# A fused two-layer transformer kernel: in the latent attention, the normalising of the probabilities moves from ScalarE to GpSimd, the pipeline is one step deeper, and there are four query buffers

## The chip, the cores and the metric

The kernel runs on one core of a Trainium2 chip. The metric is the device time of one launch in microseconds (us), the median of the timed runs. The engines are named as in the profile: PE (TensorE; PEld is its weight load), DVE (VectorE), ACT (ScalarE), POOL (GpSimd) and SP (SyncE, which issues the loads).

## The reference

Two layers are computed one after the other: a multi-head latent attention, a mixture of experts with a shared expert, a second attention, and a ternary feed-forward network. The change touches the first of them alone. Cut to what matters (B=4 batches of S=256 tokens, H=16 heads):

```python
q = rmsnorm(hidden @ q_a_w.T, q_a_ln_w) @ q_b_w.T          # 16 heads of 128 (nope) + 64 (rope)
ckv, k_pe_raw = ckv_full[..., :64], ckv_full[..., 64:]
kv = rmsnorm(ckv, kv_a_ln_w) @ kv_b_w.T
q_pe = q_pe * cos + rotate_half(q_pe) * sin
k_pe = k_pe * cos + rotate_half(k_pe) * sin
scores = einsum('bhqd,bhkd->bhqk', query, key_s) * SCALE
scores = where(causal, scores, -inf)
probs = softmax(scores)
attn = einsum('bhqk,bhkd->bhqd', probs, v)
out = attn.transpose(0, 2, 1, 3).reshape(B, S, H * VD) @ o_w.T
```

## The kernel before

`latent_attention` works in the latent space of 64 numbers: the key and value weights are folded into the query and output weights, so a head needs no keys or values of its own. To keep float32 accuracy every matrix operand is split into a high and a low part in the fp32r type (`wqh`/`wql`, `qh`/`ql`, `pth`/`ptl`, `cxh`/`cxl`, `wvh`/`wvl`), and a product is three matmuls (`three`, L182 to L184). The high part is a cast, mostly on ACT, the low part is the source minus the high part.

The 16 heads are 8 pairs p. A **unit** u is one head of one batch: 64 units, 8 to a pair. Each engine runs its own program, written as one loop over **steps**. In step s, before the change:

- PE: `scores(s)` (6 matmuls), `output(s-4)` (6), `turn(s-2)` (3 transposes of the probabilities), `context(s-3)` (4), then a piece of `aux`.
- DVE: `mask(s-1)` (L683, L686: the scores out of PSUM, scaled, masked, with their minimum), `aux_fold_lo` and `aux_scale`, `add_out` in each second step (L700), `invert(s-1)` (L693: reciprocal of the sums), `probs_lo(s-2)` (L710), `context_lo(s-3)` (L705).
- ACT: `norm(s-2)` (L779, L780: the exponentials times the reciprocals), `rotary_hi`, `fold_hi`, `queries_hi`, `exp(s-1)` (L770, L772), `probs_hi(s-2)` (L786), `context_hi(s-3)` (L791).

Everything waits on counting semaphores, and an engine works strictly in the order of its program: what waits holds up all that stands behind it. Most tiles of a unit have two buffers, taken by the parity of u.

**The queries of the next pair** are made beside this, by `aux(n)`, n = step + 7, i = n mod 8, in steps that belong to the pair before. i=0 folds the key weights (128x256 out, split by L807 on ACT and L737 on DVE), i=1 the value and output weights (128x512, L812 and L741), i = 2, 3, 5, 6 make four query pieces a = 4p to 4p+3 of 128x512 each (5 matmuls). A piece goes: PE, then DVE `aux_scale` (L724 into `st`, L726 into `qt`), then two DMAs on SP's queue that swap the halves (`bt<-st`), then POOL adds `bt` to `qt` (L871), then ACT casts it into `qh` (L821, `queries_hi`), then POOL makes `ql` (L874). `scores` of a unit waits for `ql` of its piece. `qt` has two buffers. SP also loads the packed weights `pk` of the next pair into their only buffer, once this pair's have been used; ACT's `rotary_hi` (L798) waits for that load. DVE further carries ten small parts of the routing (`Routing.part`, L447 to L480) in steps -3 to 6, and POOL issues 16 scatters of token rows (L889) and subtracts early parts of the expert weights (L882, after ACT's cast L828).

POOL has no loop over steps before the change. Its program is a loop over pairs and pieces: add, low part, add, low part, with `rotary_lo` (L855) and the rest between.

The second attention of the same program (L1651 to L1835) is built alike, and there POOL already normalises the probabilities, one `tensor_mul` of 128x384 (L1835).

## Time and profile before

| what | value |
|---|---|
| median of 3 runs | 715.75 us (711.67 to 718.3) |
| the profiled execution | 708.97 us, of which the span of the core is 707.2 us |
| PE busy over the span | 588.8 us (83%) |
| DVE busy | 494.1 us (70%) |
| ACT busy | 446.3 us (63%) |
| POOL busy | 362.2 us (51%) |
| latent attention, first mask to last `add_out` | 59.90 to 285.35 us |

A busy share is over the whole program, of which the latent attention is about a third. A step of it can be told in the trace by its mask on DVE (L683), of which there are 64, one for each unit.

### The profile page before, as it was taken

What the parts mean: (1) busy time and instruction counts of PE and PEld (TensorE: products, weight loads), DVE (VectorE), ACT (ScalarE), POOL (GpSimd) and SP (SyncE); (2) the same over time, 40 slices, a digit from 0 to 9 for tenths busy, and PEclk for the clock granted to TensorE, in tenths of its full rate; (3) what the DMA queues carried; (4) which work ended last, traced back from release to release, by engine and by line L of the source; (5) the groups of instructions that cost most, each with busy time, mean ns of one, the idle gap of its engine ahead of it and who ended that gap; (6) DMA issues with size and microseconds to landing.
All of it is one profiled execution on the core that took longest, in us unless ns stands there. A gap on an engine that the chain in (4) does not pass through costs nothing. (4 is left out here: it accounts for less than half of the span.)

```text
span 707.2 us, 13179 instructions
## 1 busy us (share of the span) xinstructions
PE 588.8 (83%) x3766; PEld 521.3 (74%) x3766; DVE 494.1 (70%) x1549; ACT 446.3 (63%) x1240; POOL 362.2 (51%) x309
## 2 busy tenths in 40 slices
PE   3666799999999987699799878689768978889896
PEld 3545698888888886488688667587646878778886
DVE  5765977877778775596456557939465734899995
ACT  3625688888787887585355445424145942899895
POOL 0315245454654660064567666516275874675753
PEclk9878999999999999899899999999989998999999
DMA  8143224223223122446666841101019970033000
GB/s 297 60 140 116 68 94 132 84 89 122 97 79 94 32 66 92 145 125 183 228 196 218 289 137 46 45 9 37 16 72 233 119 129 0 3 45 61 16 17 16
DMA packets 45878, 71.56 MB, mean 101 GB/s; under 512 B 4336, under 2 KB 34928, under 8 KB 45296
## 3 DMA queue, kind: packets, MB, share of 16 engines
q1 hardware_dynamic: 44272, 66.53, 33.0%
q0 software_dynamic: 1536, 4.20, 1.9%
q8 instruction: 32, 0.52, 0.3%
q14 instruction: 38, 0.31, 0.2%
HBM read 51.04 MB, written 15.47 MB: 94 GB/s over the span
## 5 line engine op out<-in xcount | busy, mean ns | idle before, releaser
L1293 POOL TENSOR_TENSOR rw2l<-raw,rw2h 128x1024 fp32r<-128x1024 f32 x23 | 58.1, 2524 | 77.2 <-ACT rw2h L1212 77.2
L1835 POOL TENSOR_TENSOR pn<-ex,rs 128x384 f32<-128x384 f32 x64 | 52.9, 828 | 43.1 <-DVE rs L1769 43.1
L871 POOL TENSOR_TENSOR qt<-qt,bt 64x512 f32<-64x512 f32 x32 | 41.2, 1287 | 52.8 <-DMA bt<-st 51.4
L874 POOL TENSOR_TENSOR ql<-qt,qh 128x512 fp32r<-128x512 f32 x32 | 41.2, 1287 | 50.4 <-ACT qh L821 50.4
L182 PE MATMUL o_ps<-wvh,cxh 128*128 128x256 f32 x128 | 40.7, 318 | 22.0 <-DVE cxl L705 21.7
L182 PEld LDWEIGHTS o_ps<-wvh,cxh 128*128 128x128 f32 x128 | 24.2, 189 | 30.7 <-DVE cxl L705 30.7
L1212 ACT CAST rw2h<-raw 128x1024 fp32r<-128x1024 f32 x23 | 24.1, 1050 | 34.0 <-PE rd_ps L184 23.9
L710 DVE TENSOR_TENSOR ptl<-t_ps,pth 128x384 fp32r<-128x384 f32 x64 | 35.6, 556 | 11.7 <-ACT pth L786 10.3
L1720 ACT ACTIVATE ex<-sm,nm 128x256 f32<-128x256 f32 x64 | 32.9, 513 | 16.6 <-DVE nm L1764 16.2
L1660 PE MATMUL t_ps<-ident,pn 128*128 128x128 f32 x192 | 32.9, 281 | 9.9 <-DVE ptl L1774 8.6
L770 ACT ACTIVATE sm<-sm,least 128x128 f32<-128x128 f32 x64 | 25.7, 402 | 20.9 <-DVE least L686 20.5
L1774 DVE TENSOR_TENSOR ptl<-t_ps,pth 128x384 fp32r<-128x384 f32 x64 | 35.5, 555 | 1.8 <-ACT pth L1729 1.5
L184 PE MATMUL o_ps<-wvh,cxl 128*128 128x256 f32 x128 | 36.5, 285 | 0.0
L183 PE MATMUL o_ps<-wvl,cxh 128*128 128x256 f32 x128 | 36.3, 283 | 0.0
L1729 ACT CAST pth<-t_ps 128x384 fp32r<-128x384 f32 x64 | 30.6, 478 | 6.7 <-PE t_ps L1660 4.5
L1674 PE MATMUL c_ps<-pth,vz 128*128 128x256 f32 (+1 forms) x128 | 34.6, 293 | 0.0
L182 PE MATMUL rd_ps<-rw2h,ath 128*128 128x256 f32 x92 | 26.9, 293 | 8.3 <-DVE y L1265 7.4
L693 DVE RECIPROCAL rs<-sums 128x2 f32<-128x2 f32 x64 | 10.1, 158 | 33.6 <-ACT sm L772 33.6
L786 ACT CAST pth<-t_ps 128x384 fp32r<-128x384 f32 x64 | 29.6, 462 | 6.3 <-PE t_ps L634 6.3
L634 PE MATMUL t_ps<-ident,pn 128*128 128x128 f32 x192 | 32.4, 278 | 1.2 <-ACT pn L780 1.1
L1660 PEld LDWEIGHTS t_ps<-ident,pn 128*128 128x128 f32 x192 | 20.9, 141 | 16.4 <-issue 15.7
L1480 POOL DMA_INDIRECT gy<-expert_results,rows x16 | 16.6, 1038 | 31.5 <-DVE XR L1437 27.8
(327 smaller groups left out, 2499.6 us busy)
## 6 DMA issues: line engine op xcount, KB each, us to landing
raw<-in_w SPq DMA_DIRECT2D x23, 512.0 KB, 3.9
raw<-in_w SPq DMA_DIRECT2D x8, 1024.0 KB, 5.2
...
```

Source lines behind the costliest of these rows:

```text
L182: nc.tensor.matmul(out, wh, xh, start=start, stop=False, skip_group_check=True)
L183: nc.tensor.matmul(out, wh, xl, start=False, stop=False, skip_group_check=True)
L184: return nc.tensor.matmul(out, wl, xh, start=False, stop=stop, skip_group_check=True)
L710: nc.vector.tensor_sub(ptl[u % 2][:], t_ps[u % 2][:, 0:3 * P], pth[u % 2][:]).then_inc(pt_lo, 1)
L871: nc.gpsimd.tensor_add(qt[a % 2][rows, :], qt[a % 2][rows, :], bt[b % 2][rows, :]).then_inc(q_added, 1)
L874: nc.gpsimd.tensor_sub(ql[p % 2][:, j, c * CH:(c + 1) * CH], qt[a % 2][:], qh[p % 2][:, j, c * CH:(c + 1) * CH]).then_inc(q_lo, 1)
L1293: nc.gpsimd.tensor_sub(w2l[i % 3][:], raw2[i % 3][:], w2h[i % 2][:]).then_inc(w2_lo, 1)
L1660: mm = nc.tensor.transpose(t_ps[u % 2][:, i * P:(i + 1) * P], pn[u % 3][:, part * P:(part + 1) * P], L.ident[:])
L1674: mm = nc.tensor.matmul(c_ps[g % 2][:, k * P:S], v, part[u % 3][:, k * S:S + k * P], start=(h % 4 == 0 and k == 0 and i == 0), stop=(h % 4 ...
L1720: nc.scalar.activation(ex[i][:, 0:S], sm[u % 2][:, 0:S], ACT.Exp, bias=nm[i][:, 0:1], accum_out=sums[i][:, 0:1])
L1774: nc.vector.tensor_sub(ptl[u % 3][:], t_ps[u % 2][:, 0:LIVE], pth[u % 3][:]).then_inc(pt_lo, 1)
L1835: nc.gpsimd.tensor_mul(pn[u % 3][:].rearrange("p (i c) -> p i c", c=P), ex[u % 4][:, 0:LIVE].rearrange("p (i c) -> p i c", c=P), rs[u % 4] ...
```

## The change

1. `norm` leaves ACT. It becomes one `tensor_mul` on POOL, `pn = ex * rs`, over 128x384. Since `rs` is broadcast in three blocks of 128, DVE's `invert` writes a third column with a second, 128x1 reciprocal.
2. `norm(s-2)` stays in step s, but `turn` and `probs` become those of unit s-3, `context` that of s-4, `output` that of s-5: the pipeline is one step deeper, and the loop has one step more.
3. POOL's program runs over steps as the others do: `norm`, `rotate` (the add of piece i = step+4 mod 8), `queries_lo` (i = step+3 mod 8), then `rotary_lo`, `early` or the scatters in a step of their own.
4. `qt` has four buffers instead of two, and takes the room of `st`; DVE waits for the low part of piece a-4, no more for that of a-2. `wvh` and `wvl` go from three buffers to two. The folding of the value weights moves from i=1 to i=4. SP waits with a swap for the add of piece a-2 instead of a-4.
5. On ACT `exp(s-1)` now comes first in a step, ahead of `rotary_hi`, `fold_hi` and `queries_hi`; `queries_hi` and `rotary_hi` come one step later than before.

The diff, cut to its core:

```diff
@@ -495,11 +495,11 @@
         spare = (E - SPARE) * KD * 2 * INTER
         wqh = [L.within(f"wqh{i}", [P, 2, 2 * P], F32R, spare + 4 * P * i) for i in range(2)]
         wql = [L.within(f"wql{i}", [P, 2, 2 * P], F32R, spare + 4 * P * (2 + i)) for i in range(2)]
-        qt = [L.within(f"qt{i}", [P, CH], F32, spare + 16 * P + CH * i) for i in range(2)]
-
-        st = [L.within(f"st{i}", [P, CH], F32, spare + 16 * P + CH * (2 + i)) for i in range(2)]
-        wvh = [L.sb(f"wvh{i}", [P, 2, D], F32R, ctx=ctx) for i in range(3)]
-        wvl = [L.sb(f"wvl{i}", [P, 2, D], F32R, ctx=ctx) for i in range(3)]
+        qt = [L.within(f"qt{i}", [P, CH], F32, spare + 16 * P + CH * i) for i in range(4)]
+
+        st = [L.sb(f"st{i}", [P, CH], ctx=ctx) for i in range(2)]
+        wvh = [L.sb(f"wvh{i}", [P, 2, D], F32R, ctx=ctx) for i in range(2)]
+        wvl = [L.sb(f"wvl{i}", [P, 2, D], F32R, ctx=ctx) for i in range(2)]
...
         PIECE = {2: (0, 0), 3: (0, 1), 5: (1, 0), 6: (1, 1)}
+        TURN = {0: 0, 2: 1, 3: 2, 4: 3, 5: 4, 6: 5}
         swapped = [sem("swapped0"), sem("swapped1")]
-        STEPS = range(-LEAD, U + 5)
+        STEPS = range(-LEAD, U + 6)
...
                         sp.wait_ge(scaled, a + 1)
-                        wait(sp, q_added, a - 3)
+                        wait(sp, q_added, a - 1)
...
                 for step in STEPS:
                     if 0 <= step < U:
                         scores(step)
+                    if 0 <= step - 5 < U:
+                        output(step - 5)
+                    if 0 <= step - 3 < U:
+                        turn(step - 3)
                     if 0 <= step - 4 < U:
-                        output(step - 4)
-                    if 0 <= step - 2 < U:
-                        turn(step - 2)
-                    if 0 <= step - 3 < U:
-                        context(step - 3)
+                        context(step - 4)
                     if 0 <= step + LEAD < NAUX:
                         aux(step + LEAD)
...
                 def invert(u):
                     dve.wait_ge(exped, u + 1)
                     wait(dve, normed, u - 1)
-                    nc.vector.reciprocal(rs[u % 2][:], sums[u % 2][:]).then_inc(inverted, 1)
+                    nc.vector.reciprocal(rs[u % 2][:, 0:2], sums[u % 2][:])
+                    nc.vector.reciprocal(rs[u % 2][:, 2:3], sums[u % 2][:, 1:2]).then_inc(inverted, 1)
...
-                    wait(dve, q_lo, a - 1)
-                    nc.vector.tensor_mul(qt[a % 2][:].rearrange("p (b s) -> p b s", b=2), src, tab).then_inc(scaled, 1)
+                    wait(dve, q_lo, a - 3)
+                    nc.vector.tensor_mul(qt[a % 4][:].rearrange("p (b s) -> p b s", b=2), src, tab).then_inc(scaled, 1)
...
-                    if 0 <= step - 4 < U and step % 2:
-                        add_out((step - 4) // 2)
+                    if 0 <= step - 5 < U and step % 2 == 0:
+                        add_out((step - 5) // 2)
                     if 0 <= step - 1 < U:
                         invert(step - 1)
-                    if 0 <= step - 2 < U:
-                        probs_lo(step - 2)
                     if 0 <= step - 3 < U:
-                        context_lo(step - 3)
+                        probs_lo(step - 3)
+                    if 0 <= step - 4 < U:
+                        context_lo(step - 4)
...
-                def norm(u):
-                    act.wait_ge(inverted, u + 1)
-                    wait(act, turned, u - 1)
-                    i = u % 2
-                    nc.scalar.activation(pn[i][:, 0:P], ex[i][:, 0:P], ACT.Copy, scale=rs[i][:, 0:1])
-                    nc.scalar.activation(pn[i][:, P:3 * P], ex[i][:, P:3 * P], ACT.Copy,
-                                         scale=rs[i][:, 1:2]).then_inc(normed, 1)
-
...
                 for step in STEPS:
-                    if step % 8 == 1 and 3 <= step // 8 < 3 + 2 * EARLY:
+                    if step % 8 == 3 and 3 <= step // 8 < 3 + 2 * EARLY:
                         expert_hi((step // 8 - 3) // 2, (step // 8 - 3) % 2)
-                    if 0 <= step - 2 < U:
-                        norm(step - 2)
-                    if (step + LEAD) % AUX == 6 and (step + LEAD) // AUX + 1 < PAIRS:
+                    if 0 <= step - 1 < U:
+                        exp(step - 1)
+                    if (step + LEAD) % AUX == 7 and (step + LEAD) // AUX + 1 < PAIRS:
                         rotary_hi((step + LEAD) // AUX + 1)
                     if 0 <= step + LEAD - 1 < NAUX:
                         fold_hi(step + LEAD - 1)
-                    if 0 <= step + LEAD - 3 < NAUX:
-                        queries_hi(step + LEAD - 3)
-                    if 0 <= step - 1 < U:
-                        exp(step - 1)
-                    if 0 <= step - 2 < U:
-                        probs_hi(step - 2)
+                    if 0 <= step + LEAD - 4 < NAUX:
+                        queries_hi(step + LEAD - 4)
                     if 0 <= step - 3 < U:
-                        context_hi(step - 3)
+                        probs_hi(step - 3)
+                    if 0 <= step - 4 < U:
+                        context_hi(step - 4)
...
+                def norm(u):
+                    pool.wait_ge(inverted, u + 1)
+                    wait(pool, turned, u - 1)
+                    nc.gpsimd.tensor_mul(pn[u % 2][:].rearrange("p (i c) -> p i c", c=P),
+                                         ex[u % 2][:].rearrange("p (i c) -> p i c", c=P),
+                                         rs[u % 2][:].unsqueeze(2).broadcast_to([P, 3, P])).then_inc(normed, 1)
+
+                def rotate(n):
+
+                    p, i = n // AUX, n % AUX
+                    c, j = PIECE[i]
+                    a, b, rows = 4 * p + 2 * c + j, 2 * p + c, rope_rows(j)
+                    wait(pool, L.scattered, 16 * issued)
+                    pool.wait_ge(swapped[j], 16 * 2 * (b + 1))
+                    nc.gpsimd.tensor_add(qt[a % 4][rows, :], qt[a % 4][rows, :], bt[b % 2][rows, :]).then_inc(q_added, 1)
+                    pool.wait_ge(q_added, a + 1)
+
+                def queries_lo(n):
+                    p, i = n // AUX, n % AUX
+                    c, j = PIECE[i]
+                    a = 4 * p + 2 * c + j
+                    pool.wait_ge(q_hi, a + 1)
+                    wait(pool, scored, 8 * (p - 1))
+                    nc.gpsimd.tensor_sub(ql[p % 2][:, j, c * CH:(c + 1) * CH], qt[a % 4][:],
+                                         qh[p % 2][:, j, c * CH:(c + 1) * CH]).then_inc(q_lo, 1)
+                    pool.wait_ge(q_lo, a + 1)
+
+                def early(e, h):
+                    m = slice(h * INTER, (h + 1) * INTER)
+                    pool.wait_ge(early_hi, 2 * e + h + 1)
+                    nc.gpsimd.tensor_sub(L.w1l[:, e, :, m], L.raw1[:, e, :, m],
+                                         L.w1h[:, e, :, m]).then_inc(early_lo, 1)
+                    pool.wait_ge(early_lo, 2 * e + h + 1)
+
+                issued = 0
                 rotary_lo(0)
-                for p in range(PAIRS):
-                    for a in range(4 * p, 4 * p + 4):
-                        c, j = a % 4 // 2, a % 2
-                        b, rows = 2 * p + c, rope_rows(j)
-                        if a % 4 == 3 and p + 1 < PAIRS:
-                            rotary_lo(p + 1)
-
-                        wait(pool, q_lo, a)
-                        wait(pool, L.scattered, 16 * scatters(p))
-
-                        pool.wait_ge(swapped[j], 16 * 2 * (b + 1))
-                        nc.gpsimd.tensor_add(qt[a % 2][rows, :], qt[a % 2][rows, :], bt[b % 2][rows, :]).then_inc(q_added, 1)
-                        pool.wait_ge(q_hi, a + 1)
-                        wait(pool, scored, 8 * (p - 1))
-                        nc.gpsimd.tensor_sub(ql[p % 2][:, j, c * CH:(c + 1) * CH], qt[a % 2][:],
-                                             qh[p % 2][:, j, c * CH:(c + 1) * CH]).then_inc(q_lo, 1)
-
-                    if 3 <= p < 3 + 2 * EARLY:
-                        e, h = (p - 3) // 2, (p - 3) % 2
-                        m = slice(h * INTER, (h + 1) * INTER)
-                        pool.wait_ge(early_hi, p - 2)
-                        pool.wait_ge(q_lo, 4 * p + 4)
-                        nc.gpsimd.tensor_sub(L.w1l[:, e, :, m], L.raw1[:, e, :, m],
-                                             L.w1h[:, e, :, m]).then_inc(early_lo, 1)
-                        pool.wait_ge(early_lo, p - 2)
-                    if p == 1:
-                        pool.wait_ge(L.xs_clear, 16)
-                        pool.wait_ge(L.routing.routed, 1)
-                    for i in range(scatters(p), scatters(p + 1)):
-                        nc.gpsimd.indirect_dma_start(
-                            L.xs, bass.IndirectOffsetOnAxis(ap=L.rows[:, i // NT, i % NT:i % NT + 1], axis=0),
-                            L.xn[:, i % NT, :], None).then_inc(L.scattered, 16)
+                for step in STEPS:
+                    n, p = step + LEAD, step // 8
+                    if 0 <= step - 2 < U:
+                        norm(step - 2)
+                        pool.wait_ge(normed, step - 1)
+                    if 0 <= n - 3 < NAUX and (n - 3) % AUX in PIECE:
+                        rotate(n - 3)
+                    if 0 <= n - 4 < NAUX and (n - 4) % AUX in PIECE:
+                        queries_lo(n - 4)
+                    if step % 8 == 1 and 0 <= p < PAIRS - 1:
+                        rotary_lo(p + 1)
+                    if step % 8 == 5 and 3 <= p < 3 + 2 * EARLY:
+                        early((p - 3) // 2, (p - 3) % 2)
+                    if step % 8 == 4 and 0 <= p < PAIRS:
+                        if p == 1:
+                            pool.wait_ge(L.xs_clear, 16)
+                            pool.wait_ge(L.routing.routed, 1)
+                        for i in range(scatters(p), scatters(p + 1)):
+                            nc.gpsimd.indirect_dma_start(
+                                L.xs, bass.IndirectOffsetOnAxis(ap=L.rows[:, i // NT, i % NT:i % NT + 1], axis=0),
+                                L.xn[:, i % NT, :], None).then_inc(L.scattered, 16)
+                        issued = scatters(p + 1)
```

A step's place in its pair is called k = step mod 8. Three places show what moves.

ACT's program at the step in which `rotary_hi` and a `queries_hi` meet: k=7 before.

```order
L779 ACTIVATE pn1<-sm1,rs1 128x128
L780 ACTIVATE pn1<-sm1,rs1 128x256
L798 CAST wqh1_456<-pk 128x2x128
L821 CAST qh0<-qt1_460 128x512
L770 ACTIVATE sm0,sums0<-sm0,least0 128x128
L772 ACTIVATE sm0,sums0<-sm0,least0 128x256
L786 CAST pth1<-t_ps1 128x384
L791 CAST cxh0<-c_ps 128x256
```

The same on ACT after the change, where it is k=0 (L772 and L774 are `exp`, L792 `rotary_hi`, L815 `queries_hi`, L780 `probs_hi`, L785 `context_hi`).

```order
L772 ACTIVATE sm1,sums1<-sm1,least1 128x128
L774 ACTIVATE sm1,sums1<-sm1,least1 128x256
L792 CAST wqh1_456<-pk 128x2x128
L815 CAST qh0<-qt1_460 128x512
L780 CAST pth1<-t_ps1 128x384
L785 CAST cxh0<-c_ps 128x256
```

The two `pn` rows are gone, and the casts of weights and queries stand behind `exp`, between it and `pth`.

DVE's program before, in the step with the low part of the folded value weights (k=3); the names in brackets are the semaphores waited for.

```order
L686 ISA sm0,least0<-s_ps0,consts 128x256
L686 ISA least0 128x1
L741 TENSOR_TENSOR wvl1<-x_ps1,wvh1 128x512 [waits out_done,w_hi]
L700 TENSOR_TENSOR XR<-o_ps,XR 128x512 [waits added,out_done]
L693 RECIPROCAL rs0<-sums0 128x2 [waits normed,exped]
L710 TENSOR_TENSOR ptl1<-t_ps1,pth1 128x384 [waits mixed,pt_hi]
```

And after (k=6).

```order
L687 ISA sm1,least1<-s_ps1,consts 128x256
L687 ISA least1 128x1
L743 TENSOR_TENSOR wvl0<-x_ps1,wvh0 128x512 [waits out_done,w_hi]
L702 TENSOR_TENSOR XR<-o_ps,XR 128x512 [waits added,out_done]
L694 RECIPROCAL rs1<-sums1 128x2 [waits normed,exped]
L695 RECIPROCAL rs1<-sums1 128x1
L712 TENSOR_TENSOR ptl1<-t_ps1,pth1 128x384 [waits mixed,pt_hi]
```

DVE's order is the same but for the second reciprocal; the ACT cast that `w_hi` stands for came before `exp`, and comes behind it now.

POOL's program before, two pieces and what lies between them and the next two.

```order
L871 TENSOR_TENSOR qt_459<-qt_459,bt 64x512
L874 TENSOR_TENSOR ql<-qt_459,qh 128x512
L871 TENSOR_TENSOR qt_460<-qt_460,bt 64x512
L874 TENSOR_TENSOR ql<-qt_460,qh 128x512
L871 TENSOR_TENSOR qt_459<-qt_459,bt 64x512
L874 TENSOR_TENSOR ql<-qt_459,qh 128x512
L855 TENSOR_TENSOR wql_457<-pk,wqh_455 128x2x128
```

And after, from the add of k=6 to the second step of the next pair.

```order
L865 TENSOR_TENSOR qt_459<-qt_459,bt 64x512
L854 TENSOR_TENSOR pn<-sm,rs 128x384
L865 TENSOR_TENSOR qt_460<-qt_460,bt 64x512
L874 TENSOR_TENSOR ql<-qt_459,qh 128x512
L854 TENSOR_TENSOR pn<-sm,rs 128x384
L874 TENSOR_TENSOR ql<-qt_460,qh 128x512
L854 TENSOR_TENSOR pn<-sm,rs 128x384
L865 TENSOR_TENSOR qt_461<-qt_461,bt 64x512
L847 TENSOR_TENSOR wql_457<-pk,wqh_455 128x2x128
```

The adds run one piece ahead of the low parts, and a `pn` stands between them in each step.

## Rows read from the trace of the kernel before

**Rows 1.** Busy time of one stretch of eight steps; sum of six, 91.40 to 255.70.

```profile
core 0: us, PE busy (x) PEld busy (x) DVE busy (x) ACT busy (x) POOL busy (x), PEclk, DMA share, GB/s
...
172.70:201.30 28.60, 25.89 (x184) 23.52 (x184) 21.10 (x72) 23.00 (x73) 16.33 (x13) 1.00 0.30 100
...
sum 164.30, PE 152.89 PEld 140.72 DVE 126.41 ACT 135.77 POOL 88.47; mean PE 25.48 PEld 23.45 DVE 21.07 ACT 22.63 POOL 14.74
```

**Rows 2.** Timeline of DVE over one step (start, duration, engine, line, operation, tiles).

```profile
115.33 0.28 DVE L683 CUSTOM_DVE_ANT_0 sm<-s_ps,consts 128x128 f32<-128x128 f32 x1
...
115.89 0.68 DVE L724 TENSOR_TENSOR st<-x_ps,consts 64x512 f32<-64x512 f32 x1
...
117.08 0.15 DVE L693 RECIPROCAL rs<-sums 128x2 f32<-128x2 f32 x1
117.39 0.56 DVE L710 TENSOR_TENSOR ptl<-t_ps,pth 128x384 fp32r<-128x384 f32 x1 [0.15 <-ACT pth L786]
117.86 0.41 DVE L705 TENSOR_TENSOR cxl<-c_ps,cxh 128x256 fp32r<-128x256 f32 x1
118.19 0.28 DVE L683 CUSTOM_DVE_ANT_0 sm<-s_ps,consts 128x128 f32<-128x128 f32 x1
```

**Rows 3.** Timeline of ACT over the same step.

```profile
116.00 0.40 ACT L770 ACTIVATE sm<-sm,least 128x128 f32<-128x128 f32 x1 [0.54 <-DVE least L686]
...
116.90 0.46 ACT L786 CAST pth<-t_ps 128x384 fp32r<-128x384 f32 x1
117.28 0.37 ACT L791 CAST cxh<-c_ps 128x256 fp32r<-128x256 f32 x1
117.55 0.40 ACT L779 ACTIVATE pn<-sm,rs 128x128 f32<-128x128 f32 x1
```

**Rows 4.** Timeline of ACT, one step earlier, k=7.

```profile
112.32 0.41 ACT L798 CAST wqh<-pk 128x256 fp32r<-128x256 f32 x1 [1.44 <-DMA pk<-in_pairs]
112.63 0.62 ACT L821 CAST qh<-qt 128x512 fp32r<-128x512 f32 x1
113.15 0.40 ACT L770 ACTIVATE sm<-sm,least 128x128 f32<-128x128 f32 x1
```

**Rows 5.** ACT's waits, 91.4 to 255.7 us (total, times, longest).

```profile
ACT wqh L798 <- DMA pk<-in_pairs: 7.1, 5, 1.5
ACT qh L821 <- POOL qt L871: 6.1, 7, 1.0
```

**Rows 6.** Groups by line: POOL's normalising in the second attention, and its query parts.

```profile
L1835 POOL TENSOR_TENSOR pn<-ex,rs 128x384 f32<-128x384 f32 x64 | 52.9, 828 | 43.1 <-DVE rs L1769 43.1
L874 POOL TENSOR_TENSOR ql<-qt,qh 128x512 fp32r<-128x512 f32 x32 | 41.2, 1287 | 50.4 <-ACT qh L821 50.4
```

**Rows 7.** Timeline, the first fold of value weights.

```profile
45.43 0.59 ACT L812 CAST wvh<-x_ps 128x512 fp32r<-128x512 f32 x1 [1.44 <-PE x_ps L601]
...
46.05 0.69 DVE L741 TENSOR_TENSOR wvl<-x_ps,wvh 128x512 fp32r<-128x512 f32 x1 [1.53 <-ACT wvh L812]
```

**Rows 8.** Timeline of PE over a step with a query piece, first matmul of each part.

```profile
110.75 0.28 PE L182 MATMUL s_ps<-koh,qh 128*128 128x256 f32 x1
...
112.19 0.49 PE L634 MATMUL t_ps<-ident,pn 128*128 128x128 f32 x3
...
112.98 0.39 PE L182 MATMUL x_ps<-q0h,wqh 128*128 128x512 f32 x1
...
114.13 0.28 PE L182 MATMUL s_ps<-keh,qh 128*128 128x256 f32 x1
```

**Rows 9.** Timeline of the start, 51 to 60.5 us.

```profile
51.37 1.29 POOL L871 TENSOR_TENSOR qt<-qt,bt 64x512 f32<-64x512 f32 x1 [7.17 <-DMA bt<-st]
...
54.69 0.69 DVE L726 TENSOR_TENSOR qt<-x_ps,consts 128x512 f32<-128x512 f32 x1 [2.65 <-POOL ql L874]
...
59.90 0.29 DVE L683 CUSTOM_DVE_ANT_0 sm<-s_ps,consts 128x128 f32<-128x128 f32 x1
```

**Rows 10.** Timeline of DVE at the end: a low part, the last.

```profile
281.50 0.41 DVE L705 TENSOR_TENSOR cxl<-c_ps,cxh 128x256 fp32r<-128x256 f32 x1
...
283.85 0.42 DVE L705 TENSOR_TENSOR cxl<-c_ps,cxh 128x256 fp32r<-128x256 f32 x1 [1.94 <-ACT cxh L791]
...
285.35 0.69 DVE L700 TENSOR_TENSOR XR<-o_ps,XR 128x512 f32<-128x512 f32 x1 [1.07 <-PE o_ps L184]
```

**Rows 11.** Timeline of DVE in the routing, beside POOL's L874 of 78.16 to 79.48.

```profile
78.11 0.23 DVE L471 TENSOR_TENSOR rt<-rt,before 128x64 f32<-128x64 f32 x1
78.25 1.31 DVE L472 TENSOR_TENSOR rt<-rt,before 128x64 f32<-128x64 f32 x1
```

More of the change, by code:

```diff
@@ L514, in latent_attention @@
         sums = [L.sb(f"sums{i}", [P, 2], ctx=ctx) for i in range(2)]
-        rs = [L.sb(f"rs{i}", [P, 2], ctx=ctx) for i in range(2)]
+        rs = [L.sb(f"rs{i}", [P, 3], ctx=ctx) for i in range(2)]
         s_ps = [L.ps(f"s_ps{i}", [P, 2, S], ctx=ctx) for i in range(2)]
@@ L581, in aux @@
                     p, i = n // AUX, n % AUX
-                    if i > 1 and i not in PIECE:
+                    if i not in TURN:
                         return
-                    out = x_ps[n % 2]
-                    if i in (2, 3):
-                        pe.wait_ge(w_lo, 2 * p + i - 1)
+                    out = x_ps[TURN[i] % 2]
+                    if i in (3, 6):
+                        pe.wait_ge(w_lo, 2 * p + i // 3)
                     else:
-                        wait(pe, scaled, 4 * p + {0: 0, 1: -1, 5: 2, 6: 1}[i])
+                        wait(pe, scaled, 4 * p + {0: -1, 2: 0, 4: 1, 5: 2}[i])
                     w = pk
@@ L660, in output @@
                         mm = three(nc, o_ps[:, r, :], cxh[u % 2][:, q], cxl[u % 2][:, q],
-                                   wvh[p % 3][:, h, :], wvl[p % 3][:, h, :], h == 0 and r == 0, h == 1 and r == 1)
+                                   wvh[p % 2][:, h, :], wvl[p % 2][:, h, :], h == 0 and r == 0, h == 1 and r == 1)
                     mm.then_inc(out_done, 1)
@@ L738, in aux_fold_lo @@
                     else:
[L739 to L741 removed]
+                        src = x_ps[1][:].rearrange("p (h d) -> p h d", h=2)
+                        wait(dve, out_done, 8 * (p - 1))
+                        nc.vector.tensor_sub(wvl[p % 2][:], src, wvh[p % 2][:]).then_inc(w_lo, 1)
                 dve.wait_ge(L.consts_landed, 16)
```

29 lines of the change are left out of this document (13 added, 16 removed).

## The prediction

> **What bounds the kernel now.** I read the table of engines by stretch first, then the timelines of DVE, ACT and PE over one step of the latent attention, then ACT's waits, and last its start and its end.
>
> The latent attention takes 59.90 to 285.35 us [rows 9, 10]. In its middle six stretches of eight steps take 164.3 us, 27.4 each; PE is busy 25.5 of that, ACT 22.6, DVE 21.1, POOL 14.7 [rows 1]. PE looks like the bound, but its busy time counts overlapping matmuls. By its starts a step with a query piece takes it 3.38 us (110.75 to 114.13) and one without 2.23 (110.75 to 112.98) [rows 8]. Four of each, and about 0.5 for each of the two folds, make 23.5 of the 27.4. PE waits too.
>
> What sets a bare step is a loop through DVE and ACT. Call the start of a mask T. The mask of 115.33 lets `exp` start at T+0.67, `pth` at T+1.57, `cxh` at T+1.95, `cxl` at T+2.53, and the next mask stands right behind `cxl`, at T+2.86 [rows 2, 3]. Nothing in that ring is `norm`. The two `pn` instructions start when `cxh` is through (117.55) and run in ACT's gap of about 1.3 us, until the next mask is done. `queries_hi` and the folds' casts stand in that gap too before the change, ahead of `exp`. So the 0.72 us of `norm` are hidden as things are: what they cost is only that the gap is full when something else comes late.
>
> And something does. In six stretches ACT waits 7.1 us for the load of `pk` and 6.1 us for POOL's adds [rows 5], with `exp` queued behind. At 112.32 it has waited 1.44 us, the cast of `qh` follows 0.31 us later and `exp` 0.52 us after that, at 113.15 [rows 4]. Such steps are why a stretch takes 27.4 us and not 8 x 2.86 = 22.9 plus about 1 for DVE's two full steps.
>
> **The change part by part.** k is step mod 8.
>
> *The waits go.* With `exp` first, no late add and no late `pk` can hold it. The load of `pk` is issued about a step later than before, but its reader is a step later too, and the steps between are long. I count these waits as removed.
>
> *The hidden casts come into the ring.* After the change ACT's gap ahead of `exp` is empty in seven steps of eight, and every cast of queries and weights stands between `exp` and `pth`, that is in the ring. A cast of `qh` takes 0.52, `rotary_hi` 0.31 [rows 4]. So k=3 and k=7 (a `qh` each) take 2.86 + 0.52 = 3.4, and k=0 (both) 3.7.
>
> *DVE now waits for folds.* In k=6 DVE has its mask done at T+0.6 and must wait for the cast of `wvh`, which starts only at T+1.57. The low part starts 0.62 after the cast does (45.43 to 46.05) [rows 7], at T+2.19. Then come 0.6 for it, 0.6 for `add_out` (both as long as one of the two `aux_scale` operations, 1.19 from 115.89 to 117.08 [rows 2]), about 0.2 for the two reciprocals, 0.47 for `ptl` (117.39 to 117.86) and 0.33 for `cxl`: 4.3 us. In k=2 the fold is half as wide: low part at about T+2.0, 0.33 for it, the rest alike, 3.9 us. Before, these casts ran in the gap and cost nothing.
>
> *DVE's full steps.* k=4 has `aux_scale` and `add_out`: 0.56 + 1.19 + 0.6 + 0.2 + 0.47 + 0.33 = 3.4. In k=0 that lies below ACT's 3.7. k=5 has only `aux_scale`: 2.9, the second reciprocal being worth at most 0.15.
>
> *A new wait of PE.* `queries_hi` comes a step later while `scores` stays. In k=0 the cast for piece 1 starts at T+1.88, POOL's low part (1.29 [rows 6]) at about T+2.6 and ends at T+3.9, which is 0.2 after the next mask began. Behind it on PE stand `scores`, `output` and `turn`. From the start of `scores` to that of `turn` is 1.44 (110.75 to 112.19) [rows 8], the transposes and the hand-over take 0.52, so `pth` of k=1 starts at T+2.2 and not T+1.57: k=1 takes 3.5. Piece 0 in k=7 is as late, but there k=0's own casts hold `pth` longer, and it is hidden.
>
> The stretch: 3.7 + 3.5 + 3.9 + 3.4 + 3.4 + 2.9 + 4.3 + 3.4 = 28.5 us for k = 0 to 7, against 27.4. Over six: 171.0 - 164.3 = **+6.7**. PE's 23.5 fit in it. POOL's busiest stretch has 16.33 us [rows 1]; eight `pn` of 0.83, the price in the second attention [rows 6], make 23.0 of 28.5. The mask of unit u waits for `pn` of u-2, some 5.7 us after its reciprocal's step begins; following POOL through k=3 to k=6 with three scatters and an early part I find it 0.3 us ahead at the worst place.
>
> *The start.* The first add is at 51.37; DVE's `qt` of the third piece then waits 2.65 us for a low part, and the first mask stands behind it until 59.90 [rows 9]. Four buffers remove that. POOL does add, add, low, low in 4 x 1.29 us: first low part at about 55.3, `scores` 0.8, mask at 56.2: **-3.7**. The eight steps that follow took 31.5 us, with the routing on DVE; I take them as unchanged, between -2 and +2.
>
> *The end.* From 255.7 to the last `add_out` at 285.35 it is 29.65 us. The bare steps there get one wait of 0.6 and two casts of 0.52, some of which was there before: **+1.0**. The deeper pipeline adds one drain step, 2.35 us between the last two `cxl` [rows 10], a little more where it also turns: **+2.6**. Fewer `wvh` buffers cost nothing, since the fold of a pair now comes after the last output of the pair two before.
>
> Sum: 6.7 - 3.7 + 1.0 + 2.6 = +6.6. The profiled execution of 708.97 would become 715.6. It lies 6.8 under the median of the three timed runs, 715.75, so the forecast for a median is **722.4**. A measurement of this kernel tells about 1% (7.2 us) from no change.
>
> *A price for the shared operands.* A DVE operation of 64 elements took 1.31 us where its like took 0.23, and ended with POOL's subtraction [rows 11]. In the loop of steps DVE's tensor operations take one operand from PSUM, and the reciprocals stay at 0.15 beside POOL, so only the routing's parts can suffer from more POOL work; bounds 0 and +2 us, I take 0. The Trainium skill (SBUF — State Buffer, Who interferes with whom) says that a DVE instruction with two inputs in SBUF and a GpSimd instruction that reads SBUF lock each other out for the whole instruction. The trace agrees, and by that rule with two or three more meetings of up to 0.83 us the time would be 724.
>
> **The rivals.**
>
> *POOL sets the pace (slower than the forecast, 727 to 734).* `pn` is now queued behind adds, low parts, scatters and an early part. If POOL is 1 us later in k=4 to k=6 than I have it, the 0.3 us are gone, the mask waits for `normed` and each us shows. At 1.2 us a stretch: 6.6 + 7.2 = +14, 729.5. For it: the 0.3. Against: 5.5 us idle per stretch on POOL.
>
> *The casts stay hidden (no change, 712 to 718).* If the gap in which ACT runs them lay off the ring after all, because something later ends each step, the stretches stay at 27.4 and only start and drain count: -3.7 + 2.6 = -1.1, 714.7. Against: in the bare step of rows 2 and 3 every hand-over is immediate.
>
> *Only the waits go (faster, 694 to 708).* If folds and casts did cost nothing, a stretch would be 8 x 2.9 + 2 x 0.5 = 24.2: 6 x -3.2 - 3.7 + 2.6 = -20, 695. For it: 13 us of removed waits [rows 5]. Against: each cast stands between `exp` and `pth` in the program.
>
> **How the numbers follow.** The forecast's own range is +2 to +11, 718 to 727 (start and first steps 2 us either way, the steps 0.4 a stretch): chance 0.60. POOL 0.14. Hidden casts 0.16. Only the waits 0.08. Something else 0.02. Half of the forecast's case less a little is over 7.2 us, with POOL's: slower by over 1% 0.43, within 1% 0.49, faster 0.08. The range from 714 to 731 leaves out 2 in 10.
>
> **What would show it.** Right: bare steps without pieces still 2.86 us; steps of k=2 and k=6 the longest, with DVE waiting 1 us or more for `wqh` and `wvh`; ACT idle ahead of nearly every `exp`, waiting for the mask; PE waiting for `ql` in k=1; no wait of ACT for `pk`; the first mask at about 56 and the last `add_out` at about 292. Wrong: masks that wait for POOL's `pn`, a stretch under 27 us, or a lower PE clock than the 1.00 of now, since PE would be idle more.

## The result: 2% slower, and the profile after

The kernel before measured 712.8 us (median of 10 runs, 706.84 to 726.27), the changed kernel 726.59 us (median of 10, 721.67 to 737.62). The ratio is 1.020 with an interval of 1.015 to 1.026: the change costs about 14 us. Ratios here and below leave out the slow executions of either kernel.

The profiled execution of the changed kernel took 731.68 us (span 729.8), 5 over its own median, that of before 708.97, 4 under its own. The two spans therefore can't be subtracted. The latent attention can be compared from its own start on, which is ACT's table load, at 41.60 before and at 42.80 after:

```profile
42.80 1.28 ACT L431 ACT_TABLE_LOAD   x1 [3.23 <-PEq L220]
```

| piece of the latent attention, us | forecast | before | after | difference |
|---|---|---|---|---|
| start to first mask | -3.7 | 18.30 | 15.43 | -2.9 |
| first eight steps | 0 (-2 to +2) | 31.50 | 35.28 | +3.8 |
| six stretches of eight | +6.7 | 164.28 | 171.84 | +7.6 |
| last seven steps | +1.0 | 20.49 | 22.26 | +1.8 |
| last mask to last `add_out` | +2.6 | 9.18 | 11.97 | +2.8 |
| sum | +6.6 | | | +13.0 |

The 13.0 us in this one stage are the measured difference of the medians, 13.8, to within a microsecond. The stage is read from one execution of each kernel. What stands behind it, which neither the change nor any experiment touches, took 421.9 us before and 430.2 after, and between 422.3 and 431.2 in the experiments, so a few us of each whole time say nothing of an edit. A pair of heads has eight steps: the first eight are called the first stretch, and the six in the table are the second to the seventh.

The stretches, by the same view as [rows 1] (us, busy time of PE, PEld, DVE, ACT and POOL, PE clock, DMA share, GB/s):

```profile
93.51:121.99 28.48, 25.29 (x184) 23.30 (x184) 21.19 (x79) 16.39 (x55) 19.78 (x20) 1.00 0.31 96
...
179.00:208.40 29.40, 25.55 (x184) 23.39 (x184) 21.21 (x79) 17.44 (x56) 22.95 (x22) 1.00 0.30 97
...
sum 171.84, PE 152.06 PEld 140.06 DVE 127.23 ACT 102.08 POOL 128.49; mean PE 25.34 PEld 23.34 DVE 21.21 ACT 17.01 POOL 21.41
```

ACT has lost 5.6 us of work per stretch against [rows 1], POOL has gained 6.7, PE and DVE do what they did, at the same clock of 1.00, and the stretch is 1.3 us longer. Relieving ACT freed nothing.

The step that answers to [rows 2, 3], now one with the low part of the folded value weights (k=6). DVE first, then ACT:

```profile
139.16 0.28 DVE L684 CUSTOM_DVE_ANT_0 sm<-s_ps,consts 128x128 f32<-128x128 f32 x1
...
141.31 0.69 DVE L743 TENSOR_TENSOR wvl<-x_ps,wvh 128x512 fp32r<-128x512 f32 x1 [1.52 <-ACT wvh L806]
141.92 0.68 DVE L702 TENSOR_TENSOR XR<-o_ps,XR 128x512 f32<-128x512 f32 x1
142.52 0.16 DVE L694 RECIPROCAL rs<-sums 128x2 f32<-128x2 f32 x1
...
142.65 0.54 DVE L712 TENSOR_TENSOR ptl<-t_ps,pth 128x384 fp32r<-128x384 f32 x1
143.11 0.42 DVE L707 TENSOR_TENSOR cxl<-c_ps,cxh 128x256 fp32r<-128x256 f32 x1
143.44 0.28 DVE L684 CUSTOM_DVE_ANT_0 sm<-s_ps,consts 128x128 f32<-128x128 f32 x1
```

```profile
139.83 0.40 ACT L772 ACTIVATE sm<-sm,least 128x128 f32<-128x128 f32 x1 [1.21 <-DVE least L687]
...
140.72 0.56 ACT L806 CAST wvh<-x_ps 128x512 fp32r<-128x512 f32 x1
141.18 0.47 ACT L780 CAST pth<-t_ps 128x384 fp32r<-128x384 f32 x1
141.56 0.37 ACT L785 CAST cxh<-c_ps 128x256 fp32r<-128x256 f32 x1
144.11 0.40 ACT L772 ACTIVATE sm<-sm,least 128x128 f32<-128x128 f32 x1 [2.18 <-DVE least L687]
```

ACT stands idle for 1.21 us ahead of `exp` and for 2.18 after this step, and the cast of `wvh` that would have fitted there runs behind `exp`. DVE has waited 1.52 us for it, and all of DVE's work of the step comes after that wait: 4.28 us from mask to mask.

The step that answers to [rows 4], with `rotary_hi` and `qh`, is k=0 now:

```profile
147.49 0.40 ACT L772 ACTIVATE sm<-sm,least 128x128 f32<-128x128 f32 x1 [1.24 <-DVE least L687]
...
148.38 0.39 ACT L792 CAST wqh<-pk 128x256 fp32r<-128x256 f32 x1
148.68 0.61 ACT L815 CAST qh<-qt 128x512 fp32r<-128x512 f32 x1
149.20 0.47 ACT L780 CAST pth<-t_ps 128x384 fp32r<-128x384 f32 x1
```

The wait of 1.44 us for `pk` is gone, and so is every wait of [rows 5] in the six stretches. In their place stand these (us in total, times, longest; from 95 to 250 us, which is 5.4 of the six stretches):

```profile
ACT sm L772 <- DVE least L687: 48.1, 38, 2.2
...
PEld s_ps L182 <- POOL ql L874: 12.0, 10, 1.4
...
DVE wql L739 <- ACT wqh L801: 7.9, 6, 1.3
DVE wvl L743 <- ACT wvh L806: 7.6, 5, 1.5
```

PE's wait for the low part of a query piece, the partner of [rows 8], costs 0.64 us at `pth` in k=1:

```profile
150.74 0.39 PE L182 MATMUL s_ps<-koh,qh 128*128 128x256 f32 x1 [1.19 <-POOL ql L874]
...
152.27 0.49 PE L635 MATMUL t_ps<-ident,pn 128*128 128x128 f32 x3
```

Mean lengths of the steps, over six stretches:

| k | 0 | 1 | 2 | 3 | 4 | 5 | 6 | 7 | sum |
|---|---|---|---|---|---|---|---|---|---|
| forecast | 3.7 | 3.5 | 3.9 | 3.4 | 3.4 | 2.9 | 4.3 | 3.4 | 28.5 |
| after | 3.68 | 3.62 | 3.80 | 3.37 | 3.50 | 3.01 | 4.28 | 3.38 | 28.6 |
| before | 2.94 | 3.41 | 4.05 | 2.86 | 3.54 | 3.31 | 2.86 | 4.43 | 27.4 |

The end, as [rows 10]:

```profile
295.73 0.41 DVE L707 TENSOR_TENSOR cxl<-c_ps,cxh 128x256 fp32r<-128x256 f32 x1
298.09 0.42 DVE L707 TENSOR_TENSOR cxl<-c_ps,cxh 128x256 fp32r<-128x256 f32 x1 [1.94 <-ACT cxh L785]
299.58 0.69 DVE L702 TENSOR_TENSOR XR<-o_ps,XR 128x512 f32<-128x512 f32 x1 [1.07 <-PE o_ps L184]
```

### The profile page after: what moved, and what is told of

The parts are those of the page before. It is cut to its first block and busy times, and to the rows that moved or that the text cites. A ratio compares the mean times of both kernels' runs of the same rounds, so it can differ in the third digit from the quotient of the medians.

```text
span 729.8 us, 13191 instructions
## 1 busy us (share of the span) xinstructions
PE 598.4 (82%) x3766; PEld 527.8 (72%) x3766; DVE 499.6 (68%) x1613; ACT 401.7 (55%) x1112; POOL 413.4 (57%) x373
## 5 line engine op out<-in xcount | busy, mean ns | idle before, releaser
L772 ACT ACTIVATE sm<-sm,least 128x128 f32<-128x128 f32 x64 | 25.8, 403 | 93.9 <-DVE least L687 82.8
L854 POOL TENSOR_TENSOR pn<-sm,rs 128x384 f32<-128x384 f32 x64 | 53.0, 828 | 29.1 <-DVE rs L695 22.5
L874 POOL TENSOR_TENSOR ql<-qt,qh 128x512 fp32r<-128x512 f32 x32 | 40.9, 1279 | 34.7 <-DVE rs L695 15.4
L182 PEld LDWEIGHTS o_ps<-wvh,cxh 128*128 128x128 f32 x128 | 24.2, 189 | 28.5 <-DVE cxl L707 28.1
L1677 PE MATMUL t_ps<-ident,pn 128*128 128x128 f32 x192 | 32.9, 281 | 9.9 <-DVE ptl L1791 8.9
L780 ACT CAST pth<-t_ps 128x384 fp32r<-128x384 f32 x64 | 29.9, 467 | 9.2 <-PE t_ps L635 9.2
L1668 PE MATMUL s_ps<-kz,qs 128*128 128x128 f32 (+1 forms) x128 | 28.3, 304 | 4.2 <-DVE mx L1775 3.1
```

Source lines behind the costliest of these rows:

```text
L182: nc.tensor.matmul(out, wh, xh, start=start, stop=False, skip_group_check=True)
L854: nc.gpsimd.tensor_mul(pn[u % 2][:].rearrange("p (i c) -> p i c", c=P), ex[u % 2][:].rearrange("p (i c) -> p i c", c=P), rs[u % 2][:].unsq ...
L874: nc.gpsimd.tensor_sub(ql[p % 2][:, j, c * CH:(c + 1) * CH], qt[a % 4][:], qh[p % 2][:, j, c * CH:(c + 1) * CH]).then_inc(q_lo, 1)
L1668: mm = nc.tensor.matmul(s_ps[u % 2][:, r, 0:(r + 1) * P], qs[:, g, q], kz[h // 8][b % 2][:, g, 0:(r + 1) * P], start=True, stop=True, skip ...
L1677: mm = nc.tensor.transpose(t_ps[u % 2][:, i * P:(i + 1) * P], pn[u % 3][:, part * P:(part + 1) * P], L.ident[:])
```

## The experiments

Of each kernel the same five pieces were read from its trace. "Start" is ACT's table load to the first mask, "stretch" the mean of six. The row of e8 has its own pieces and the interval of e11, the same kernel in more rounds. Where a diff lists calls on one line, these are the loop's calls in their order. A stretch has a granted clock of 1.00 in the traces; in the first eight steps it was 0.89 before, 0.85 after, and 0.80 to 0.97 in the experiments, and the changed kernel and e7, whose edit does not touch these steps, differ there by 0.4 us. Differences of a few tenths in that column are not read.

| kernel | start | first 8 | stretch | last 7 | drain | ratio to before |
|---|---|---|---|---|---|---|
| before | 18.30 | 31.50 | 27.38 | 20.49 | 9.18 | 1 |
| after | 15.43 | 35.28 | 28.64 | 22.26 | 11.97 | 1.020 (1.015 to 1.026) |
| e1 after, casts ahead of `exp` | 15.86 | 30.17 | 25.37 | 20.40 | 11.97 | 0.987 (0.979 to 0.996) |
| e2 after, `norm` on ACT | 15.43 | 32.76 | 28.61 | 21.95 | 11.96 | 1.021 (1.010 to 1.032) |
| e3 before, deeper | 18.40 | 29.45 | 27.31 | 20.53 | 11.98 | 1.003 (0.999 to 1.008) |
| e4 before, `exp` ahead of the casts | 18.10 | 32.76 | 27.96 | 21.31 | 9.17 | 1.015 (1.006 to 1.024) |
| e5 after, rotary last | 15.30 | 34.44 | 28.28 | 21.76 | 12.66 | one run |
| e6 after, folds ahead | 15.44 | 36.21 | 26.82 | 22.28 | 11.96 | one run |
| e7 after, scatters early | 15.44 | 34.92 | 28.79 | 21.54 | 11.97 | one run |
| e8, e11 old depth, `norm` on ACT, casts ahead | 16.12 | 29.01 | 25.60 | 19.99 | 9.17 | 0.982 (0.977 to 0.988) |
| e9 before, rotary behind `exp` | 18.11 | 31.93 | 26.64 | 20.46 | 9.16 | 0.993 (0.989 to 0.997) |
| e10 after, third scatter apart | 14.88 | 34.95 | 28.43 | 21.55 | 11.97 | one run |

**e1.** The main theory, A, is that of the prediction: the casts behind `exp` cost the time.

```diff
-  exp(step - 1);  rotary_hi(...);  fold_hi(...);  queries_hi(...)
+  fold_hi(...);  queries_hi(...);  exp(step - 1);  rotary_hi(...)
```

> The changed kernel with one edit on ACT: fold_hi and queries_hi stand ahead of exp in the step, rotary_hi behind it. Theory A (the stretches of 28.5 us are made by the casts that stand between exp and pth, and by DVE waiting for the folds' casts behind exp): a stretch of eight steps falls to 24.2 to 25.5 us, k=2 and k=6 to about 2.9, 20 to 28 us less in all than the changed kernel, a ratio to the kernel before of 0.98 to 0.993. Rival B (POOL's queue sets the pace since it also normalises): stretches stay within 0.5 us of 28.5 and the ratio at 1.02.

Measured 701.38 us, ratio 0.987. The stretch falls from 28.6 to 25.4. ACT at k=6:

```profile
129.46 0.59 ACT L806 CAST wvh<-x_ps 128x512 fp32r<-128x512 f32 x1 [0.49 <-PE x_ps L602]
130.12 0.40 ACT L772 ACTIVATE sm<-sm,least 128x128 f32<-128x128 f32 x1
```

The same cast now runs in the gap ahead of `exp`, while DVE masks, and the step takes 3.08 us, not 4.28. Theory A holds; one reordering of ACT turns the change from 2% slower into 1% faster. It also takes 5.1 us off the first eight steps, with `pn` still on POOL.

**e2.** Is the move of `norm` to POOL worth anything?

```diff
- pool: norm(step - 2) at the head of each step
+ act:  norm(step - 2) at the head of each step
```

> The changed kernel with norm back on ACT, two activations at the head of its step; everything else as changed. Theory A: norm runs in ACT's gap ahead of exp and stands on nobody's path, so the stretches stay at 28.5 (up to 0.5 more in the four with a cast of expert weights, 0.9 less in the one of 29.4), and the first eight steps lose 1 to 2 us of DVE's waits for POOL: ratio to before 1.013 to 1.021. Rival B (POOL's queue): stretches fall to about 27.4 or under, ratio near 1.00.

724.24 us, ratio 1.021, as the changed kernel. The ordinary stretches are the same to 0.2 us (28.51 for 28.48 in the first of them), though ACT is 5.9 us busier in each. The rival in which POOL's queue sets the pace asked for 27.4 or less:

```profile
89.51:118.02 28.51, 25.32 (x184) 23.36 (x184) 21.20 (x79) 22.31 (x72) 13.16 (x12) 1.00 0.30 96
```

Two places move: the fifth stretch falls by 0.7, and the first eight steps fall by 2.5, more than the 1 to 2 expected. Part of the latter can be read step by step, in the parts of the routing that DVE carries there. DVE in the changed kernel, then in e2 (where L480 took 0.17):

```profile
77.87 1.26 DVE L469 TENSOR_SCALAR cnt<-st 128x8 f32<-128x8 f32 x1
...
85.75 0.79 DVE L480 TENSOR_SCALAR te<-tsum 1x23 int32<-1x23 f32 x1
```

```profile
75.67 0.16 DVE L469 TENSOR_SCALAR cnt<-st 128x8 f32<-128x8 f32 x1
```

and POOL in the changed kernel:

```profile
76.90 0.83 POOL L854 TENSOR_TENSOR pn<-sm,rs 128x384 f32<-128x384 f32 x1 [2.54 <-DVE rs L695]
77.81 1.30 POOL L865 TENSOR_TENSOR qt<-qt,bt 64x512 f32<-64x512 f32 x1
84.33 0.83 POOL L854 TENSOR_TENSOR pn<-sm,rs 128x384 f32<-128x384 f32 x1 [5.22 <-DVE rs L695]
85.23 1.28 POOL L865 TENSOR_TENSOR qt<-qt,bt 64x512 f32<-64x512 f32 x1
```

L469 begins 0.06 us after POOL's add and ends 0.02 after it; L480 ends 0.03 after the next. With `pn` ahead of it on POOL, the add has slid onto DVE's part. The two steps, the fifth and the sixth, take 5.53 and 6.14 us against 4.43 and 5.42 in e2: 1.8 of the 2.5 us. The granted clock does not make these lengths, for e5, e7 and e10 have the same 5.53 and 6.14 to 0.01 us, with clocks of 0.81 to 0.97 in the sixth.

This is what `pn` costs the changed kernel, not what the change costs the kernel before, which had meetings of its own. Its L472 took 1.31 us [rows 11], and its L475 took 0.89, where it takes 0.17 after:

```profile
79.97 0.89 DVE L475 CAST rows<-rv 128x16 int32<-128x16 f32 x1
```

Its fifth step was 6.55 us long, a microsecond longer than after. The durations of the routing's parts over the first eight steps sum to 7.2 us before, 8.7 after and 7.5 in e2, so against the kernel before the meetings are worth about 1.5 us more.

**e3.** The depth alone.

```diff
-  output(step - 4);  turn(step - 2);  context(step - 3)
+  output(step - 5);  turn(step - 3);  context(step - 4)
```

> The kernel before with nothing but the deeper pipeline (turn, context and output one step later, one step more). Theory A: one more drain step, 2.8 us, and stretches as before, 27.4: ratio 1.003 (1.000 to 1.007). Rival C (the extra step in flight costs or gains in each stretch, by PE having other work at hand): stretches change by 0.5 us or more, ratio outside that.

713.37 us, ratio 1.003. The stretch stays (27.31), the drain grows by 2.8, the first eight steps give 2.1 back. In the stretches a deeper pipeline hides nothing that was not hidden.

**e4.** The order on ACT alone, in the kernel before.

```diff
-  norm(step - 2);  rotary_hi(...);  fold_hi(...);  queries_hi(...);  exp(step - 1)
+  norm(step - 2);  exp(step - 1);  rotary_hi(...);  fold_hi(...);  queries_hi(...)
```

> The kernel before with one edit on ACT: after norm comes exp, and rotary_hi, fold_hi and queries_hi stand behind it, ahead of probs_hi. Theory A: waits of exp for the load of pk and for POOL's adds go, and the casts come into the ring, k=3 with fold and add_out becomes the longest at about 4.3: stretches of 27.7 to 28.5 against 27.4, ratio 1.003 to 1.012. Rival D (the waits that were removed are worth more than the casts): stretches under 27, ratio under 1.00.

720.11 us, ratio 1.015. The stretch is 27.96, in the range; the whole came out above it. The stage is 5.3 us longer, with 1.3 in the first eight steps and 0.8 in the last seven beside the stretches; the rest of the 9.6 us lies outside it, in code that the edit does not touch, and 5.3 us too is within the interval. That e4 and e2 both have 32.76 in the first eight steps is a coincidence: the second step takes 6.53 us in the one and 4.60 in the other. These steps do not split into shares of single edits, as the depth alone took 2.1 off them in e3.

**e5.** `rotary_hi` last on ACT, since in the changed kernel its wait for the first `pk` holds the cast of `qh` behind it (3.66 us at 58.08, and the second mask then waits 1.83 for its scores).

```diff
-  exp(step - 1);  rotary_hi(...);  fold_hi(...);  queries_hi(...)
+  exp(step - 1);  fold_hi(...);  queries_hi(...);  rotary_hi(...)
```

> The changed kernel with one edit on ACT: rotary_hi stands behind fold_hi and queries_hi, no more ahead of them. One look. Theory E (at the start the second query cast stands behind rotary_hi, which waits for the load of pk, now issued behind the fold of the value weights; POOL's second low part, the scores of unit 1 and the second mask wait for it): the length of the first step falls from 4.0 to 2.0 to 3.0 us and the first eight steps from 35.3 to about 33 to 34.5; the stretches stay at 28.5. Rival F (the first eight steps are longer through POOL's locks on DVE's routing parts and the slower PE clock alone): they stay within 0.5 of 35.3.

725.0 us in one run. The first step falls from 4.03 to 2.03 us, as expected, but the second grows by 0.8 and the eighth by 0.4, and the eight fall by 0.8 only, so that wait is not the main cost of them. The drain is 0.7 longer, which stays open. The stretches fell by 0.4, which was not expected: `qh` of piece 1 is 0.3 us earlier in k=0, so PE waits less for its low part, and k=1 takes 3.26, not 3.62.

**e6.** The folds' casts alone ahead of `exp`.

```diff
-  exp(step - 1);  rotary_hi(...);  fold_hi(...);  queries_hi(...)
+  fold_hi(...);  exp(step - 1);  rotary_hi(...);  queries_hi(...)
```

> The changed kernel with fold_hi alone moved ahead of exp; queries_hi and rotary_hi stay behind it. One look. Theory A: k=6 falls from 4.28 to about 2.9 and k=2 from 3.80 to 3.4, the rest stays: a stretch of 26.7 (26.5 to 27.2). If the casts of the queries and not DVE's wait for the folds made the length, it would stay near 28.

714.74 us in one run. k=6 falls from 4.28 to 3.00 and k=2 from 3.80 to 3.38; of the rest only k=1 moves, by 0.2. So 1.7 of the 3.3 us that e1 gives back are DVE's two waits for folds. The first eight steps are 0.9 longer than in the changed kernel, so their share of what e1 gives back does not come from the folds alone.

**e7 and e10.** The fifth stretch (29.40) and the last seven steps are longer than the others would have them; they are where POOL issues three scatters.

```profile
190.09 0.83 POOL L854 TENSOR_TENSOR pn<-sm,rs 128x384 f32<-128x384 f32 x1
191.20 1.01 POOL L905 DMA_INDIRECT expert_rows<-xn,rows  x1 [0.28 <-POOL pn L854]
192.51 0.96 POOL L905 DMA_INDIRECT expert_rows<-xn,rows  x1 [0.30 <-issue]
193.78 0.96 POOL L905 DMA_INDIRECT expert_rows<-xn,rows  x1 [0.31 <-issue]
194.76 0.84 POOL L854 TENSOR_TENSOR pn<-sm,rs 128x384 f32<-128x384 f32 x1
195.68 2.37 POOL L881 TENSOR_TENSOR w1l_all<-raw,w1h_all 128x1024 fp32r<-128x1024 f32 x1
```

The reciprocals for this last `pn` were written at 192.4 to 192.6, so it starts some 2 us late, and ACT's `pth` of the same step starts 0.9 us late:

```profile
195.74 0.48 ACT L780 CAST pth<-t_ps 128x384 fp32r<-128x384 f32 x1 [0.78 <-PE t_ps L635]
```

e7 has three scatters in each of the early pairs and two in the late ones:

```diff
-            return 2 * NT * max(0, p - 1) // (PAIRS - 1)
+            return 3 * max(0, p - 1) if p < 4 else 2 * p
```

> The changed kernel with the 16 scatters dealt out differently: 3 in each of the second and third pair's steps and 2 in each later one, where it had 3 in the fifth and the eighth. One look. Theory G (three scatters of 1.3 us, and once an early part behind them, make POOL's normalising too late for the mask two units on): the fifth stretch falls from 29.4 to 28.5 us and the last seven steps from 22.3 to about 21.6; the second and third rise by no more than 0.7 together. Rival H (that stretch is longer through ACT's cast of the expert weights or a load): 29.4 stays.

722.97 us in one run. The fifth stretch is 28.50 and the last steps lose 0.7, as expected, but the second and third now have 29.41 and 29.40, a rise of 1.8 together where at most 0.7 was expected. Three scatters cost 0.9 without an early part behind them too. e10 has at most two in a row:

```diff
-                    if step % 8 == 4 and 0 <= p < PAIRS:
-                        for i in range(scatters(p), scatters(p + 1)):
+                    if step % 8 in (4, 7) and 0 <= p < PAIRS:
+                        mid = min(scatters(p) + 2, scatters(p + 1))
+                        first, last = (scatters(p), mid) if step % 8 == 4 else (mid, scatters(p + 1))
+                        for i in range(first, last):
```

> The changed kernel, with POOL issuing at most two scatters of token rows in k=4, and a third, where there is one, in k=7. If the fifth stretch is longer than the others (29.4 against 28.5) and the last seven steps are 0.7 us longer because three scatters in a row make the pn behind them late, both go: the fifth stretch 28.5, the last seven steps 21.5 to 21.7, and no stretch rises. If it is the third scatter as such, wherever it stands, 29.4 stays, with the long step moved to k=0. The rest as in the changed kernel: first eight steps 34.5 to 35.5, drain 12.0.

728.57 us in one run; from first mask to last add it is 239.0 us, against 241.4 in the changed kernel. In the fifth stretch:

```profile
177.79:206.28 28.49, 25.30 (x184) 23.34 (x184) 21.20 (x79) 17.34 (x56) 23.01 (x22) 1.00 0.30 100
```

As expected: 28.49, the last seven steps 21.55, and nothing rises elsewhere. It is the row of three that costs, 1.6 us of the 13.

**e8 and e11.** The version that the others point to: e2 with the casts ahead of `exp` and the old depth, so of the change the four buffers, the spacing of the folds and POOL by steps are left, with `rotary_hi` behind `exp` and it and `queries_hi` a step later.

```diff
-  output(step - 5);  turn(step - 3);  context(step - 4)
+  output(step - 4);  turn(step - 2);  context(step - 3)
- act: norm; exp; rotary_hi; fold_hi; queries_hi; probs_hi(step - 3); context_hi(step - 4)
+ act: norm; fold_hi; queries_hi; exp; rotary_hi; probs_hi(step - 2); context_hi(step - 3)
```

> POOL's program by steps and the four query buffers are kept; norm is back on ACT, the pipeline has its old depth, fold_hi and queries_hi stand ahead of exp and rotary_hi behind it. Theory A: stretches of 24.5 to 25.7 us, one drain step less (2.8 us) and no normalising on POOL: 2 to 6 us less than the run with the casts ahead of exp, ratio to the kernel before 0.975 to 0.987. Rival I (the normalising on POOL or the deeper pipeline is what makes the short stretches possible, since norm and casts together overfill ACT's gap of 1.3 us): stretches above 26, ratio above 0.99.

> The version with the change's four query buffers, fold order and POOL by steps, but norm on ACT, the casts ahead of exp and the old depth, once more and in more rounds, for an interval. By the one set of runs so far (699.28 against 714.16): ratio 0.974 to 0.987, with the whole interval under 0.99. If that set was a lucky one, the ratio is over 0.99.

699.28 us against 714.16 the first time, 700.41 against 711.56 the second, ratio 0.982 (0.977 to 0.988). It beats both kernels, with stretches 0.2 us longer than e1's and the drain of 9.17. ACT's waits over 157 us of the stretches are 15 us in all, and none is for `pk` or for POOL ([rows 5] had 13.2 of such). The two long ones in e11:

```profile
ACT sm L772 <- DVE least L687: 8.9, 18, 0.5
ACT pth L788 <- PE t_ps L635: 5.0, 14, 0.4
```

**e9.** How much of that gain is the wait for `pk`? In the kernel before, `rotary_hi` alone goes behind `exp`.

```diff
-  norm(step - 2);  rotary_hi(...);  fold_hi(...);  queries_hi(...);  exp(step - 1)
+  norm(step - 2);  fold_hi(...);  queries_hi(...);  exp(step - 1);  rotary_hi(...)
```

> The kernel before with one thing of the change: ACT's rotary_hi (L798) stands behind exp, not ahead of it. What is asked: how much of a stretch of the kernel before is the wait for pk, which ACT pays five times in six stretches, 7.1 us in all. Theory A, the ring of mask, exp, pth, cxl and mask: with rotary_hi behind exp the wait no longer holds exp, but the cast of 0.31 us stands in the ring, and qh is behind exp only in the other steps. A late pk holds pth only by what is left of it after exp, about 0.7 us less. Stretches 26.5 to 27.1 against 27.4, stage 1.5 to 5 us shorter, ratio 0.993 to 0.999. Rival: the wait is as long as the load is late, wherever it stands, since whatever comes behind it is needed next; then 27.3 to 27.6 and a ratio within 0.3% of 1.

707.06 us, ratio 0.993 (0.989 to 0.997). k=7 falls from 4.43 to 3.63, the stretch by 0.7. The wait for POOL's adds grew:

```profile
ACT qh L821 <- POOL qt L871: 8.6, 12, 1.0
```

So the position of `rotary_hi` gives 0.7 of the 1.8 us a stretch by which e8 is faster than before; the other 1.0 belongs to the buffers, POOL's order, the spacing of the folds and the later step of `queries_hi`, which were not taken apart.

## Why the prediction was right in the stretches and too small in its sum

The forecast was 722.4 us, made as +6.6 on the median of 715.75 known then. The kernel before came out at 712.8 over ten runs, so the rise was 13.8 where 6.6 was forecast. The rise lies outside the forecast's own +2 to +11. The time of 726.59 lies in the stated range only because of its width, and it comes within 4.2 us of the forecast by luck: the three runs known then had a median 3 us above that of the ten, and on 712.8 the same sum gives 719.4. The likeliest outcome by the text was "within 1%", and it is 2% slower. By its size alone the result would speak for the rival in which POOL sets the pace (+14); the stretches and e2 speak against it.

- **The stretches: right in mechanism, and in size but for 0.9.** Casts and folds in the ring: k=0, 2, 3, 6, 7 within 0.1 us. (The terms given for k=6 add up to 4.39, not 4.3; 4.28 was measured.) e1 and e4 show it from both sides (28.6 to 25.4, 27.4 to 28.0), e6 the folds' share. That `norm` had been hidden is shown by e2, where it is back on ACT and the stretches stay.
- **POOL "0.3 us ahead at the worst place": failed.** In the step with three scatters POOL is late, and it costs 0.9 in the fifth stretch and 0.7 in the last steps (e7, e10). The prediction gives no price for a scatter; each holds POOL for 1.0 us, with a gap of 0.3 ahead of it. The rival in which POOL sets the pace of every stretch did not come true: five of six have 28.45 to 28.51, and they stay when e2 takes `pn` off POOL. Why `pth` waits in that step is open. Its transposes stand at 194.26 in the trace, yet `pth` starts only at 195.74, 0.1 after the end of the late `pn`, which is of a later unit.
- **The first eight steps, taken as 0: failed, +3.8.** This is the largest miss. The prediction put the casts into the ring for the six stretches and the last steps, but not for the first eight, where ACT's order is the same; it names no reason but the routing on DVE. In the changed kernel that order is worth 5.1 us there: with the casts ahead of `exp`, and `pn` still on POOL, they take 30.17 (e1), less than before. The sixth step grew most, from 3.70 to 6.14, and it has DVE's wait for a fold that e1 removes:

```profile
82.77 0.69 DVE L743 TENSOR_TENSOR wvl<-x_ps,wvh 128x512 fp32r<-128x512 f32 x1 [1.52 <-ACT wvh L806]
```

`pn` on POOL is worth 2.5 us there (e2). Together that is twice the 3.8, and the deeper pipeline by itself took 2.1 off these steps (e3), so how the 3.8 is made up stays open. The collision of POOL with DVE's routing the text had named, with bounds of 0 and +2, and took 0; it grew by about 1.5, while POOL's busy time in these steps went from 11.0 us to 17.9. The Trainium skill (SBUF — State Buffer, Who interferes with whom) also counts casts and `tensor_scalar` operations among those that can take the shared ports. The trace agrees: 0.16 us became 1.26 for L469, with one input. The estimate that the prediction gives by that section's rule, 724 instead of 722.4, is 1.6 us and close to that 1.5.

- **The start: -2.9, not -3.7.** The first mask of the changed kernel comes at 58.23, not 56.2. 1.2 of the 2.0 is a later start of the stage. Most of the other 0.8 is a wait between POOL's first two adds, which the prediction had back to back:

```profile
54.42 1.27 POOL L865 TENSOR_TENSOR qt<-qt,bt 64x512 f32<-64x512 f32 x1 [0.65 <-DMA bt<-st]
```

- **"No wait of ACT for `pk`": right in the stretches, wrong at the start**, where the load comes behind the fold that is now at i=4, and ACT waits 3.66 us. With `rotary_hi` last (e5) the eight steps are 0.8 us shorter.
- **The last seven steps: +1.8, not +1.0**, and 0.7 of it is the scatters. **The drain: +2.8, not +2.6**, in e3 by itself too. The last `add_out` comes at 299.58, not at about 292.
- **"Only the waits go"** would have been -20. The waits did go, and e1 and e8 (stretches of 25.4 and 25.6, against 24.2 in that rival) show that most of this gain in the stretches was there to be had; in e1 another order on ACT is the only edit.
